# Relational graph layers and slice attention: four product banks for the table build, self products inside the accumulation, per-step one-hots, and a rewritten tail

## The edit

The build gives each of the four chunks a product bank and a residual buffer of its own. Layer 1's relation weights are loaded first, chunk by chunk. The self product (`x @ self_w`) is no longer a product of its own that VectorE adds to `base`; it opens the accumulation of a tile in place of a product with zeros, and `base` holds the transposed rows instead. The logit weights, step tables and sortedness test are spread over the first tiles, and the loops over tiles are unrolled. One-hots are made by one tensor_scalar per step of 128 columns, 21 steps for each of 16 tiles, where one broadcast tensor_tensor made several steps at a time. In the second layer the weights of the next-to-last tile come before the last tile's sums. The tail multiplies pairs of heads as blocks of 128 with zeroed off-diagonal parts (set by a GpSimd memset among the gathers), shares copies between ScalarE and VectorE, and reads the output's weights from `swT` in place.

```diff
-LATE = 2
+LATE = 4
 SHARE = -(-(ET + NT - 1) // (NT - LATE))
-CUTS = (0, 4, 10, SHARE)
+CUTS = tuple(SHARE * q // 4 for q in range(5))
...
+        build_chunk = [bank[n] for n in ("c0", "c1", "t0", "t1")]
...
+                    if layer and c == 4 * RING:
+                        nc.gpsimd.memset(pair_area, 0.0).then_inc(pairs_set, 1)
...
+            for c in range(CH):
+                for k in range(K2):
+                    act.dma_start(wrel[:, k, c * CW:(c + 1) * CW]..., W1[2 * c:2 * c + 2, k * P:(k + 1) * P, :]...).then_inc(ld_w1[c], 16)
...
+            def transform(j):
                 for c in range(CH):
-                    act.wait_ge(part_sent[c], (j + 1) * 16)
+                    if j:
+                        act.wait_ge(part_sent[c], j * 16)
                     hi(j, c)
-                    if c == 2 and more:
-                        save_xT(j + 1, 1 - par)
+                    if c == 0 and j + 1 < NT:
+                        root(j + 1)
+                    if c == 2 and j + 1 < NT:
+                        save_xT(j + 1, base[:, j + 1, :])
                     mid(j, c)
...
             def rest(tile, c):
-                if c != 1:
-                    dve.wait_ge(lo_ready, tile * CH + max(c - 1, 0) + 1)
+                if tile:
+                    dve.wait_ge(lo_ready, (tile - 1) * CH + c + 1)
                 subtract_hi(tile, c)
...
+            def hots(tile, q):
+                for n in range((tile - LATE) * SHARE + CUTS[q], (tile - LATE) * SHARE + CUTS[q + 1]):
+                    s = (HOT_FROM + n) % STEPS
+                    last = nc.vector.tensor_scalar(out=onehot[:, s, :], in0=node_no[:, :], scalar1=seg[:, s:s + 1], scalar2=None, op0=ALU.is_equal)
+                last.then_inc(onehot_ready, 1)
...
+            for j in range(LATE, NT):
+                row_stats(j + 1)
+                hots(j, 0)
+                rest(j, 0)
+                row_norm(j + 1)
...
+                hots(j, 1)
+                rest(j, 1)
...
-                    for k in range(K2):
-                        last = mm(bank["self"][:, 0:D], xT[:, par, k, :], wself[:, k, :], start=(k == 0), stop=(k == K2 - 1))
-                    last.then_inc(self_mm, 1)
...
+                    elif tile < NT:
+                        pe.wait_ge(res_ready, n - CH + 1)
+                    to = build_chunk[c] if tile < NT else chunk[c % 2]
...
-                zero(aggs[i % 2], True)
+                for k in range(K2):
+                    mm(aggs[i % 2], base[:, NT - 1 - i, k * P:(k + 1) * P], wself[layer][:, k, :], start=(k == 0), stop=True, skip_group_check=True)
...
             for i in range(NT):
+                if i == NT - 1:
+                    weigh(i - 1)
                 add_tile(1, i)
-                if i:
+                if i == NT - 1:
+                    slices(i - 1)
+                elif i:
                     weigh(i - 1)
...
-            for h2 in range(2):
-                rows = slice(h2 * G, (h2 + 1) * G)
-                for a in range(HP):
-                    last = mm(bank[MIX_BANKS[a // 2]][rows, (a % 2) * D:(a % 2 + 1) * D], attT[0:G, a, rows], vo[0:G, 2 * a + h2, :], start=True, stop=True)
+            for a in range(HP):
+                last = mm(bank[MIX_BANKS[a // 2]][:, (a % 2) * D:(a % 2 + 1) * D], attT[:, a, :], vo[:, a, :], start=True, stop=True)
...
-                    pe.wait_ge(tile_copied, j + 1)
-                    pe.wait_ge(out_added, j + 1)
+            for j in range(NT):
+                if j > 1:
+                    pe.wait_ge(out_ready, j - 1)
                     for a in range(HP):
-                        last = mm(bank[f"c{par}"][:, 0:D], swTile[:, par, a, :], mix[:, a, :], start=(a == 0), stop=(a == HP - 1))
+                    last = mm(bank[f"c{j % 2}"][:, 0:D], swT[:, a, j * P:(j + 1) * P], mix[:, a, :], start=(a == 0), stop=(a == HP - 1))
```

More of the change, by code:

```diff
@@ L87, in rgcn_slice_attention @@
         seg = sb("seg", [P, STEPS])
-        wself = sb("wself", [P, K2, D])
+        wself = [sb(f"wself{layer}", [P, K2, D]) for layer in range(2)]
         wlog = sb("wlog", [P, K2, HG])
@@ L168, in rgcn_slice_attention @@
         tokC = cut(ringf, HP, G)
-        qkvT = [cut(ringf, HP, G) for _ in range(3)]
+        qkT = [cut(ringf, HP, G) for _ in range(2)]
         att = cut(ringf, HP, G)
         attT = cut(ringf, HP, P)
-        vo = cut(ringf, H, D)
+        vo = cut(ringf, HP, D)
         amax, asum = cut(ringf, HP), cut(ringf, HP)
@@ L271, in _ @@
             assert n == SMALL_LOADS
[L274 to L292, removed]
+            for j in range(NT):
+                if j + 2 < NT:
+                    rows = min(P, N - (j + 2) * P)
+                    sp.wait_ge(xn_ready, j + 1)
+                    sp.dma_start(xin[0:rows, j % 2, :], x[(j + 2) * P:(j + 2) * P + rows, :]).then_inc(xin_full[j % 2], 16)
+                for c in range(CH):
+                    sp.wait_ge(lo_ready, j * CH + c + 1)
+                    sp.dma_start(msg_tiles[0][j, :, c * 2 * ROW:(c + 1) * 2 * ROW],
+                                 parts[:, c, :, :, :].rearrange("p r h d -> p (r h d)")).then_inc(part_sent[c], 16)
             sp.wait_ge(ends_ready, 1)
             with sp.If(sp.value_load(unsorted[0:1, 0:1]) > 0):
-                sp.wait_ge(onehot_ready, 3 * (NT - LATE))
+                sp.wait_ge(onehot_ready, CH * (NT - LATE))
                 for n3, arr in enumerate((src, dst, rel)):
@@ L321, in _ @@
             sp.dma_start(wout, W_out.rearrange("(a p) m -> p a m", p=P)).then_inc(ld_tail, 16)
[L323 to L330, removed]
+            for j in range(NT):
+                rows = TAIL if j == NT - 1 else P
+                sp.wait_ge(out_ready, j + 1)
+                sp.dma_start(out[j * P:j * P + rows, :], res[0:rows, j % 2, :]).then_inc(res_sent[j % 2], 16)
             for par in range(2):
-                sp.wait_ge(res_sent[par], 16 * (NT // 2 + 1))
+                sp.wait_ge(res_sent[par], 16 * (NT // 2))
         @block.gpsimd
@@ L514, in _ @@
             root(NT)
+            load_x(2)
             for i in range(1, NT):
-                root(NT + i)
+                if i < NT - 1:
+                    root(NT + i)
+                    if i + 2 < NT:
+                        load_x(i + 2)
                 weigh(i - 1)
-            weigh(NT - 1)
+            root(2 * NT - 1)
+            save_swT(NT - 2)
+            save_xT(3 * NT - 1, xT[:, :, :].rearrange("p k n -> p (k n)"))
+            act.wait_ge(logit_ready, NT)
+            nc.scalar.activation(logit[:, :], logit[:, :], ACT.Exp).then_inc(exp_ready, 1)
             save_swT(NT - 1)
             act.wait_ge(sums_done, 1)
-            for m in range(K2):
-                nc.scalar.copy(ttn[:, m, :], bank[f"t{m}"][:, :]).then_inc(ttn_ready, 1)
+            nc.scalar.copy(ttn[:, 0, :], bank["t0"][:, :]).then_inc(ttn_ready, 1)
             act.wait_ge(qkv_mm, 1)
-            for n3, name in enumerate(("agg0", "tr", "self")):
-                nc.scalar.copy(qkvT[n3], bank[name][:, 0:HP * G].rearrange("p (a g) -> p a g", a=HP)).then_inc(qkv_saved, 1)
+            nc.scalar.copy(qkT[0], bank["agg0"][:, 0:HP * G].rearrange("p (a g) -> p a g", a=HP)).then_inc(qkv_saved, 1)
+            act.wait_ge(pairs_set, 1)
+            for h2 in range(2):
+                rows = slice(h2 * G, (h2 + 1) * G)
+                nc.scalar.copy(vT_pair[rows, :, rows], bank["self"][rows, 0:HP * G].rearrange("p (a g) -> p a g", a=HP)).then_inc(qkv_saved, 1)
             act.wait_ge(score_ready, 1)
@@ L627, in one_hots @@
                     op=ALU.is_equal).then_inc(onehot_ready, 1)
-            def transform(j, jj, par, more, hots=True):
-                dve.wait_ge(self_mm, j + 1)
-                nc.vector.tensor_tensor(out=tile_at(base, j), in0=bank["self"][:, 0:D], in1=b1_bo[:, :], op=ALU.add).then_inc(self_free, 1)
-                if more:
-                    dve.wait_ge(xin_full[1 - par], (jj + 1 + par) * 16)
-                    stats_of(j + 1, xin[:, 1 - par, :])
-                first = (j - LATE) * SHARE
-                if hots:
-                    one_hots(first, CUTS[1])
-                rest(j, 0)
-                if more:
-                    normalize(j + 1, xin[:, 1 - par, :], 1 - par)
-                if hots:
-                    one_hots(first + CUTS[1], CUTS[2] - CUTS[1])
-                rest(j, 1)
-                if hots:
-                    one_hots(first + CUTS[2], CUTS[3] - CUTS[2])
-                rest(j, 2)
-                rest(j, 3)
@@ new lines, in _ @@
+            row_stats(0)
+            row_norm(0)
+            row_stats(1)
+            rest(0, 0)
+            row_norm(1)
+            dve.wait_ge(ld_edges, 16 * EDGE_LOADS)
+            chunk_starts(ch)
+            rest(0, 1)
+            steps_from(ch, 0)
+            rest(0, 2)
+            steps_from(ch, 1)
+            rest(0, 3)
+            row_stats(2)
+            steps_from(ch, 2)
+            rest(1, 0)
+            row_norm(2)
```

(223 more changed lines are left out.)

219 lines of the change are left out of this document (101 added, 118 removed).

## The program it belongs to

```python
def _rgcn_layer(x, W, self_w, b, src, dst, edge_type, num_nodes):
    xW = jnp.einsum('ni,rio->rno', x, W)          # 2500x256 by 8x256x256
    msg = xW[edge_type, src]
    agg = jax.ops.segment_sum(msg, dst, num_segments=num_nodes)
    return agg + x @ self_w + b
# h = relu(layer 1 of layernorm(x)); x = x + layer 2 of h
...
# slice attention on layernorm(x): H = 8 heads, D = G = 64
fx_mid = (x @ W_fx + b_fx)...; x_mid = (x @ W_x + b_x)...
slice_weights = softmax((x_mid @ W_slice + b_slice) / temp)
slice_token = einsum('bhnc,bhng->bhgc', fx_mid, slice_weights) / (slice_norm + 1e-05)
q, k, v = slice_token @ W_q, slice_token @ W_k, slice_token @ W_v
out_slice = softmax(q k^T * SCALE) @ v
out_x = einsum('bhgc,bhng->bhnc', out_slice, slice_weights)
return out_x @ W_out + b_out                      # added to x
```

## Where the time went without the edit

| | before |
|---|---|
| time, median of 3 runs | 1140.46 us (1139.34 to 1141.75) |
| the profiled execution's own time, and its span | 1139.83 us, 1138.1 us |
| TensorE busy | 849.8 us (75%) |
| VectorE busy | 457.8 us (40%) |
| ScalarE busy | 296.7 us (26%) |
| GpSimd busy | 725.4 us (64%) |
| gathers: count, busy, first and last start | 626, 606.5 us, 223.5 us and 1042.4 us |
| chain that ended last | TensorE 35%, GpSimd 22%, DMA 22%, issue 19% |

### Its profile

How to read it: one execution, slowest core, us unless ns; L and a number is a source line. 1 busy time by engine, 2 the same in 40 slices (tenths; PEclk the granted TensorE clock), 3 DMA queues, 4 the chain that set the end, 5 groups by cost and what they waited for, 6 DMA issues and landing times.

```text
span 1138.1 us, 14161 instructions
## 1 busy us (share of the span) xinstructions
PE 849.8 (75%) x3161; PEld 443.2 (39%) x3190; DVE 457.8 (40%) x845; ACT 296.7 (26%) x532; POOL 725.4 (64%) x730
## 2 busy tenths in 40 slices
PE   5699999578888888886755478777776667456588
PEld 3344444234444444442321134444443333223357
DVE  2778888435545444442200235443323221000424
ACT  2255555313323222321100123332222111000132
POOL 2256666577777777777777177777777777775000
PEclk9899999879999999999856688997888776565779
DMA  5244444668878887887755355555555555555002
GB/s 163 105 180 180 184 189 184 226 198 262 260 252 248 255 276 235 270 264 237 215 158 157 118 156 155 152 154 157 154 156 156 157 155 158 156 158 153 1 18 72
DMA packets 81127, 201.56 MB, mean 177 GB/s; under 512 B 16104, under 2 KB 30044, under 8 KB 81084
## 3 DMA queue, kind: packets, MB, share of 16 engines
q0 software_dynamic: 40064, 123.12, 38.2%
q1 hardware_dynamic: 22948, 40.84, 10.0%
q10 hardware_dynamic: 18072, 37.11, 8.8%
HBM read 135.53 MB, written 65.47 MB: 177 GB/s over the span
## 4 chain that ended last, share of the span: by engine, by line
PE 35%; POOL 22%; DMA 22%; issue 19%; DVE 2%; ACT 1%; POOLq 0%; SPq 0%; ACTq 0%; DVEq 0%; PEldq 0%
DMA ring<-msg,idx 20%; POOL ring L366 13%; PE agg L995 9%; POOL area L374 8%; PE c L887 6%; PE agg L997 4%; PE t L958 4%; PE c L1100 3%; PE t L998 2%; PE c L951 2%; DMA msg<-area 1%; PE self L882 1%; PE tr L942 1%; PE c L962 1%; PE t L1090 0%
## 5 line engine op out<-in xcount | busy, mean ns | idle before, releaser
L366 POOL DMA_INDIRECT ring<-msg,idx x626 | 606.5, 969 | 218.1 <-issue 133.7
L887 PE MATMUL c<-area,xT 128*128 128x512 f32 x640 | 303.2, 610 | 24.4 <-DVE area L614 24.4
L995 PE MATMUL agg<-ring,onehot 128*128 x996 | 190.0, 335 | 131.8 <-SPq L314 120.2
L995 PEld LDWEIGHTS agg<-ring,onehot 128*128 x996 | 105.5, 106 | 218.3 <-issue 192.1
L887 PEld LDWEIGHTS c<-area,xT 128*128 128x128 f32 x640 | 118.6, 195 | 152.1 <-issue 90.8
L374 POOL TENSOR_TENSOR area<-area 128x512 bf16<-128x512 f32 x80 | 114.6, 1433 | 99.0 <-ACT area L434 99.0
L997 PE MATMUL agg<-ring,onehot 128*128 x304 | 128.0, 431 | 61.3 <-SPq L314 50.7
L430 ACT CAST area<-c 128x512 bf16<-128x512 f32 x160 | 92.8, 580 | 218.5 <-PE c L887 190.5
L614 DVE TENSOR_TENSOR area<-c,area 128x512 f32<-128x512 f32 x160 | 110.1, 688 | 97.4 <-ACT area L430 96.2
L434 ACT CAST area<-area 128x512 bf16<-128x512 f32 x160 | 99.3, 621 | 74.8 <-DVE area L614 73.2
L998 PE MATMUL t<-ring,onehot 128*128 x332 | 99.9, 301 | 23.9 <-SPq L314 21.2
(11 more groups left out here) (161 smaller groups left out, 608.4 us busy)
## 6 DMA issues: line engine op xcount, KB each, us to landing
msg<-area SPq DMA_DIRECT2D x80, 384.0 KB, 2.3
msg<-area ACTq DMA_DIRECT2D x80, 384.0 KB, 4.1
ring<-msg,idx POOLq DMA_INDIRECT x626, 3.1
xin<-in_x SPq DMA_DIRECT2D x19, 128.0 KB, 2.2
xin<-in_x ACTq DMA_DIRECT2D x19, 128.0 KB, 3.9
out<-onehot SPq DMA_DIRECT2D x19, 128.0 KB, 1.7
area<-in_L_gnn_W ACTq DMA_DIRECT2D x2, 1024.0 KB, 10.3
area<-in_L_gnn_W SPq DMA_DIRECT2D x2, 1024.0 KB, 7.4
```

The lines of the kernel that those rows point to most:

```text
L366: nc.gpsimd.indirect_dma_start(ring[:, c % RING, :], None, (msg1, msg2)[layer], bass.IndirectOffsetOnAxis(ap=idx[:, at:at + 1].bitcast(u32 ...
L887: last = mm(chunk[c % 2][:, :], xT[:, par, k, :], wrel[:, k, c * CW:(c + 1) * CW], start=(k == 0), stop=(k == K2 - 1))
L995: last = mm(aggs[i % 2], hot, rows(part * D, (part + 1) * D), start=False, stop=True, skip_group_check=True)
```

## A guess before measuring

Gathers stay paced by GpSimd at about 1.25 us each, so the start moves everything behind it. Savings 37 + 9 + 2.7 + 3 + 2 - 1 = 52.7, taken as 52 us, give 1088 us, 8 times in 10 between 1070 and 1110.

## Measured

Faster: a run takes 1.3% less time than it did.

The changed kernel takes 1124.88 us (median of 4; 1122.63 to 1126.03) beside 1139.9 us for the kernel before: ratio 0.987, 95% interval 0.9839 to 0.9901. It is 15 us faster, where 52 us were forecast. At 1.3% this is under the 2% that separates "faster" from "same", so it is the "same" to which the forecast gave 0.02.

The account below looks back on a forecast made before the run.

Parts of the forecast that it names:

- the tail: After the last gather: reordered weights give 9 us, paired mixing 2.7 us, shorter copies 3 us.
- about 1 us between: Between the layers: the moved self product gives about 2 us, the new memset costs about 1.
- the build's term: Message table before the first gather: ends at 186 us against the first gather at 223.5 us, 37 us less.
- one-hots cut per step leave shorter blocks in front of each subtraction: Table build on VectorE: with four banks, shorter one-hots bring a tile from 9.11 to 8.1 us.
- the new head: Start of the table build: logit weights, small loads and step tables interleaved, second tile at about 23 us.
- The slower case: Table build: 21 one-hots at 0.41 us each, VectorE over 12 us a tile, about 1165 us; slower had chance 0.04.
- The loop's pace: Table build: ScalarE copy, VectorE subtraction, ScalarE cast take 1.93 us a chunk, 7.7 us for a tile's four.
- the order: End of layer 2: next-to-last tile's weights before the long last tile; 9 of 11.7 us between slice products counted.
- what follows the last slice products: End of the kernel: paired mixing halves a 5.34 us group, 2.7 us, and shorter copies give 3 us.

## Review

### Why the prediction was wrong

The forecast was 1088 us (1070 to 1110), made of 37 us from the table build, 14.7 us from the tail and about 1 us between. The kernel takes 1124.88 us, beside 1139.9 us before. The kernel became faster, but by its tail alone: the build's term, the largest, failed, and its sign too (the first gather came 3.3 us later).

**The step that failed: "one-hots cut per step leave shorter blocks in front of each subtraction", so a tile takes 8.1 us.** A steady tile went from 9.11 to 10.37 us. The main cause: the small VectorE one-hots stop while GpSimd computes the low part of a chunk, and go on when that ends (a subtraction from 101.77 to 102.92 us, one-hots resumed at 102.90). Five one-hots that meet a subtraction take 1.83 us instead of 0.89 us, and in a steady tile three of the four groups meet one. The groups stand in front of the subtraction that VectorE and ScalarE hand on to each other, so the stops, 1.90 us of a steady tile's chain, lengthen its path, and over the tiles with one-hots the longer tiles use up the 16.3 us that the new head had gained. Cutting that GpSimd work from 256 to 2 columns, with the same 336 one-hots, gave 7.85 us a tile, the first gather at 186.2 us and 1084.65 us. Leaving GpSimd's work whole and reading the one-hots' node numbers in float32 from PSUM took the stops away too; there a one-hot is slower, and the kernel took 1109.23 us. With broadcast one-hots in the same places, and all else as changed, a steady tile took 7.77 us and the kernel 1089.07 us.

The Trainium skill states a rule (SBUF — State Buffer, section Who interferes with whom): a VectorE tensor_scalar in a two-port mode and a GpSimd instruction need the same port pair, and the later one waits for the whole of the other. With this waiting the traces agree: one-hots from SBUF reach 1237 ns, with GpSimd's part cut 280 ns, from PSUM 347 ns. In which mode the one-hots ran no run shows.

**The sign was there in the profile before.** There GpSimd's subtractions took between 1.15 and 1.92 us for one shape, and a 512-column broadcast took 1.38 us behind a subtraction that had started first, where a 768-column one that started first took 0.95 us and the subtraction 1.67 us:

```profile
L374 POOL TENSOR_TENSOR area<-area x80: 1151/1159/1922, 24.3 to 217.6; 128x512 bf16<-128x512 f32 x80
```
```profile
99.80 1.15 POOL L374 TENSOR_TENSOR area<-area 128x512 bf16<-128x512 f32 x1 [0.70 <-ACT area L434]
...
100.12 1.38 DVE L623 TENSOR_TENSOR onehot<-node_no,seg 128x512 bf16 x1
...
102.54 0.95 DVE L623 TENSOR_TENSOR onehot<-node_no,seg 128x768 bf16 x1
...
102.83 1.67 POOL L374 TENSOR_TENSOR area<-area 128x512 bf16<-128x512 f32 x1 [1.88 <-ACT area L434]
```

I read the 1.93 us a chunk of the first tile, which has no one-hots, as the loop's pace with one-hots, and put the rest of the tile down to the length of the blocks. The length of the other engine's instruction counts as well.

**The slower case had the right place and the wrong reason.** It gave 1165 us if each of a tile's 21 one-hots cost 0.41 us by itself. Undisturbed, five take 0.89 us; the mean of 377 ns, where the median is 243 ns, comes from the few that wait.

**The loop's pace was right.** The forecast took 1.93 us a chunk for what the loop can do. The last tile keeps it with one-hots that meet no subtraction, and with the stops out of the way a tile took 7.85 us or, with broadcasts, 7.77 us. That the first gather came at 186.2 us with GpSimd's work cut, where 186 was forecast, is in part luck: 19 tiles at 7.85 instead of 8.1 us are 4.8 us less than counted, the second tile's conversion began at 25.2 us and not at 23, and the early tiles and the end took 11.9 us where 9 were counted. What the four banks gave alone, and what the interleaved head gave alone, no run shows.

**The tail was right in kind and a little small.** Behind the last gather 95.7 us became 77.4 us, 18.3 us against the 14.7 counted. With the old order of the last two tiles' weights put back alone the kernel took 1134.43 us, so the order gives 9.6 us (9 were counted; in the traces before and after, the last tile's slice products come 11.2 us sooner behind the last gather). The traces put 7.1 us on what follows the last slice products (5.7 counted, the mixing going from 5.34 to 1.99 us). This tail is the whole measured gain.

**Between the gathers nothing was won:** 818.9 us became 820.1 us, where 1 us less was forecast. The runs with the changed kernel's gathers spread from 818.1 to 821.4 us here, so a difference of 1 us can't be told.

### What to carry to other kernels

Before work is cut into small fast VectorE instructions, look at what GpSimd runs beside it: a one-hot that takes 0.22 us by itself took up to 1.24 us beside a subtraction of 1.15 us, and the waits stood on the path. Among forms of equal cost prefer the one that holds up the engine with slack: the broadcast form lengthened GpSimd's subtractions from a median of 1156 to 1341 ns and made the kernel 36 us faster. A loop's pace read from a tile without some of the work is a bound; tiles with that work reach it only where the added work waits for nobody.

### What the runs showed of the hardware

- The waits of VectorE and GpSimd go both ways. With small one-hots GpSimd's subtraction kept to 1152 to 1384 ns and VectorE stopped; with broadcasts of 5 or 6 steps the subtraction went up to 1875 ns, and the broadcasts had a median of 820 ns and a maximum of 1632 ns. The Trainium skill (SBUF — State Buffer, section Who interferes with whom) says that the order of issue decides who blocks. Two meetings in one tile of the broadcast run agree: where the subtraction started first (153.18 us) it took 1.15 us and the broadcast 1.63 us, where the broadcast did (156.05 us) it took 0.82 us and the subtraction 1.54 us.
- A 128-column one-hot had a median of 247 ns from bfloat16 in SBUF (with GpSimd's work cut) and 341 ns from float32 in PSUM; five in a row took 0.90 and 1.35 us. In the second form no wait for GpSimd was seen among 294.
